# The first three weight units move from SyncE's DMA queue to ScalarE's own

## The chip, the cores and the metric

The kernel runs on all 8 cores of one Trainium2 chip, each with one element of the batch and its own copy of all weights. The metric is the device time in microseconds of the slowest core. Three runs of the kernel before gave 330.75, 330.95 and 331.39 us, a median of 330.95 us. The two dies hold cores 0 to 3 and 4 to 7; nothing is exchanged between cores.

## The reference

```
x  = L0_attn_x                                   # (8, 512, 512) float32
xn = layernorm(x)                                # no gain, no bias
q, k, v = xn @ Wq.T, xn @ Wk.T, xn @ Wv.T        # 16 heads of 128
q, k = rope(q), rope(k)
attn = softmax(causal(q k^T / sqrt(128)))        # 512 x 512 for each head
y1 = (attn v) / 3.0 @ Wo.T
g, u = (xn @ gate_w.T) * gate_s, (xn @ up_w.T) * up_s      # 1408 hidden
y2 = ((silu(g) * u) @ down_w.T) * down_s
return x + y1 + y2
```

## The kernel before

Each core holds its 512 x 512 input as four tiles of 128 rows (x0 to x3, 256 KB each, in `acc`). The weights are cut into 97 units of 128 x 512 float32, 256 KB each, in the order in which they are used (`unit_order`, `UNITS`): unit 0 is the first quarter of the value weights of head group 0, unit 1 the query weights of head 0, unit 2 the key weights of head 0, units 3 to 5 the other three quarters of the value weights, then the rest.

Every product is computed in three passes with float32r operands, a high and a low part of each. So each unit is loaded into a stage (`w_stage`, five buffers; unit 5 goes to `mask`), ScalarE writes its high part to the ring (`split_w`, L755 to L759), and GpSimd or VectorE writes the low part (L906 to L908, L962 to L965). x goes through VectorE's statistics (`statistics`, L1000; `variance`, L1004 and L1006), GpSimd's reciprocal root (`root`, L914), VectorE's `normalise` (L1013), four transposes on TensorE (`transpose_x`, L455), ScalarE's high part (`split_x`, L763) and VectorE's low part (L1019).

Each engine works through its own list in order, and semaphores tie the lists together. What bears on the change is the start:

- SyncE issues all loads, one after another, on one DMA queue: x0, x1, units 0, 1 and 2, x2, x3, units 3, 4 and 5, the cos and sin tables, then the rest. From unit 6 on it waits for a stage to come free. Each load has a semaphore of its own, so the order in which loads land doesn't matter for correctness.
- VectorE: `statistics(0)`, `variance(0)`, `statistics(1)`, `variance(1)`, `normalise(0)`, `normalise(1)`, `split_x(0)`, `split_x(1)`, and then the same for tiles 2 and 3. So even the normalising of tile 0 stands behind the statistics of tile 1, which wait for x1.
- ScalarE: unit 0, `split_x(0)`, unit 1, `split_x(1)`, units 2 and 3, `split_x(2)`, unit 4, `split_x(3)`, unit 5. ScalarE's table load stands ahead of its first ACTIVATE.
- GpSimd: `root(0)`, `root(1)`, then, after both tiles are normalised, the low parts of units 0 and 1, then `root(2)`, `root(3)`.
- TensorE: 24 matmuls on zeros to warm it up (`warm_up(0)`, L450), `transpose_x(0)`, 2 more, `transpose_x(1)`, `first_value_parts(0, HI)` (L501, needs unit 0 and tile 0), 3 more, `first_value_parts(1, HI)` (L501), `first_high(0)` (L461, needs units 1 and 2), and so on. From there TensorE has work in a row.

Of the kernel before, what the change touches and what calls it, by code (L numbers as in the profile page):

```python
# [171 lines left out]
def units_at(point):  # L172
    return [u for u in range(len(UNITS)) if POINT[u] == point]
# [23 lines left out]
def stage_turn(u):  # L197

    return u if u < SPARE_UNIT else u - 1


def staged_before(u):

    turn = stage_turn(u) - STAGES
    return turn if turn < SPARE_UNIT else turn + 1
# [19 lines left out]
def nth(u):  # L225

    return sum(e == LO_ON[u] for e in LO_ON[:u + 1])
# [10 lines left out]
def build(nc, x_dram, w_dram, ffns_dram, down_dram, const_dram, out):  # L238
    x_tiles = x_dram.rearrange("(t p) d -> t p d", p=P)
    out_tiles = out.rearrange("(t p) d -> t p d", p=P)  # L240
    with ExitStack() as ctx:
# [144 lines left out]
        def staged(u):  # L386

            return mask[:] if u == SPARE_UNIT else stage[:, stage_turn(u) % STAGES]

        def landed(u):  # L390

            return w_in[STAGES if u == SPARE_UNIT else stage_turn(u) % STAGES]
# [12 lines left out]
        @block.sync  # L405
        def _(sp):
            def load_x(t):
                sp.dma_start(acc[:, t], x_tiles[t]).then_inc(x_in[t], 16)

            def load_unit(u):  # L410
                if u > SPARE_UNIT:

                    before = staged_before(u)
                    sp.wait_ge(w_lo[LO_ON[before]], nth(before))
                sp.dma_start(staged(u), w_dram[u]).then_inc(landed(u), 16)

            load_x(0)
            load_x(1)
            load_unit(0)
            load_unit(1)  # L420
            load_unit(2)
            load_x(2)
            load_x(3)
            load_unit(3)
            load_unit(4)
            load_unit(5)
            for dst, at in ((cos, C_COS), (sin, C_SIN)):
                sp.dma_start(dst[:], const_dram[:, at:at + T]).then_inc(tables_in, 16)
            for u in range(6, len(UNITS)):
                load_unit(u)  # L430
                if u == FFN0:
                    sp.dma_start(down_s[:], down_dram).then_inc(scales_in, 16)
                    sp.dma_start(gu_s[:], ffns_dram).then_inc(scales_in, 16)
            for t in range(TT):

                for n in [n for n, piece in enumerate(PIECES) if piece[0] == t]:
                    sp.wait_ge(sum_done[n], 1)
                sp.dma_start(out_tiles[t], acc[:, t]).then_inc(sum_out, 16)
            sp.wait_ge(sum_out, 16 * TT)

        @block.tensor
        def _(pe):
# [98 lines left out]
            def scores(s):  # L541
                pe.wait_ge(qk_lo[0], s + 1)
                pe.wait_ge(qk_hi[1], s + 1)
                for bank, tiles in enumerate(SCORE_ORDER):
                    for i in tiles:
                        _, at, width = SCORE_AT[i]
                        if i == 0:

                            both = p_sc[bank][:, at:at + 2 * P].rearrange("p (part n) -> p part n", part=2)
                            for q_part in (LO, HI):  # L550
                                mm = pe.matmul(both, qk[:, 0, q_part, 0:P], qk[:, 1, :, 0:P],  # L551
                                               start=q_part == LO, stop=q_part == HI)
                            continue
                        for q_part, k_part in ((LO, HI), (HI, HI), (HI, LO)):
                            if k_part == LO:
                                pe.wait_ge(qk_lo[1], s + 1)
                            mm = pe.matmul(p_sc[bank][:, at:at + width], qk[:, 0, q_part, i * P:(i + 1) * P],  # L557
                                           qk[:, 1, k_part, 0:width], start=q_part == LO, stop=k_part == LO)
                    mm.then_inc(score_done, 1)

            def transpose_probs(s):
                pe.wait_ge(prob_done, TT * s + TT)
                for bank, tiles in enumerate(SCORE_ORDER):
                    for j in [TT - 1 - i for i in tiles]:
                        _, at, width = PROB_AT[j]
                        for i in range(j, TT):
                            block_at = score_cols(i).start + j * P
                            to = at + (i - j) * P
                            mm = pe.transpose(p_sc[bank][:, to:to + P], probs[:, block_at:block_at + P], ident[:])  # L569
                    mm.then_inc(pt_done, 1)  # L570

            def attend(s):
                g, h = divmod(s, HG)
                pe.wait_ge(v_lo, TT * g + TT)
                if s:

                    pe.wait_ge(y_lo, s)
                first, last = TT - 1 - ORDER[0], TT - 1 - ORDER[-1]
                for bank, tiles in enumerate(SCORE_ORDER):
                    pe.wait_ge(pt_hi, 3 * s + bank + 1)  # L580
                    for j in [TT - 1 - i for i in tiles]:
                        _, at, width = PROB_AT[j]
                        cols = slice(BANK_START[bank] + at, BANK_START[bank] + at + width)
                        for v_part, p_part in ((LO, HI), (HI, HI), (HI, LO)):
                            if p_part == LO:
                                pe.wait_ge(pt_lo, 3 * s + bank + 1)
                            mm = pe.matmul(p_y[:, j * P:], v[:, g % 2, v_part, j, h * DH:(h + 1) * DH],  # L587
                                           probs_t[:, p_part, cols], start=j == first and v_part == LO,
                                           stop=j == last and p_part == LO)
                mm.then_inc(y_done, 1)  # L590
# [163 lines left out]
        def _(act):  # L754
# [60 lines left out]
            def split_units(units):  # L815
                for u in units:
                    split_w(u)

            def low_part_size(i):
# [4 lines left out]
                if n:  # L824
# [2 lines left out]
                nc.scalar.activation(mask[:], w_part(u, LO).bitcast(F32), ACT.Abs,  # L827
                                     accum_out=lo_size[:, i:i + 1]).then_inc(lo_size_act, 1)

            first = units_at(START)  # L830
            split_units(first[0:1])
            split_x(0)
# [439 lines left out]
```

## Time and profile before

| | |
|---|---|
| median of three runs | 330.95 us (330.75 to 331.39) |
| the profiled execution | 331.14 us |
| its span on the slowest core, core 2 | 329.4 us (328.3 to 329.4 over the cores) |
| busy on core 2 | PE 322.7 us (98%), DVE 222.2, ACT 210.2, POOL 171.1 |
| read from HBM | 27.01 MB, 85 GB/s over the span |

The profile is of one execution. Times in it are microseconds from the first instruction of the core; PE is TensorE's matmuls, DVE is VectorE, ACT ScalarE, POOL GpSimd, SP SyncE. The profiled execution took 331.14 us, 1.7 us more than its span: what lies ahead of the first and behind the last instruction.

### The profile page before, as it was taken

Reading aid. Unit: us, or ns where it says so; the run is one execution under the profiler, and the core shown is the slowest. Engines: PE = TensorE matmul, PEld = TensorE weight load, DVE = VectorE, ACT = ScalarE, POOL = GpSimd, SP = SyncE. Lnnn points to the kernel's source line nnn. Section 1 sums busy time; section 2 is a strip of 40 time slices with the busy share of each in tenths; the row PEclk is TensorE's granted clock in tenths of the full one; section 3 lists DMA queues with packets and bytes.
Section 4 is the critical chain, followed back from the end, with each engine's and each line's share of the span. In section 5 each row is a group of like instructions: output and inputs, shape, how many; then the busy total and the mean of one; then the engine's idle time right before and its main releaser. Section 6 shows DMA issues by size and latency. Waiting matters only on the chain.

```text
span 329.4 us, 4884 instructions; the slowest of 8 cores (328.3 to 329.4 us)
## 1 busy us (share of the span) xinstructions
PE 322.7 (98%) x1635; PEld 275.1 (84%) x1635; DVE 222.2 (67%) x477; ACT 210.2 (64%) x457; POOL 171.1 (52%) x179
## 2 busy tenths in 40 slices
PE   8999999999999999999999999999999999999994
PEld 8888888888888888888888888888888878878882
DVE  3777758668966665859565655889999965551343
ACT  2568767779856574868464648798888757652320
POOL 2647555477855445487554446697977541310004
PEclk9999999999999999999999999999999999999999
DMA  7923332023650202136302011456537366000003
GB/s 171 257 83 96 99 64 55 12 64 96 156 133 1 67 0 64 34 96 159 98 0 66 16 50 34 127 126 166 164 104 177 115 175 162 32 0 2 0 1 132
DMA packets 15595, 28.41 MB, mean 86 GB/s; under 512 B 1872, under 2 KB 1872, under 8 KB 15568
## 3 DMA queue, kind: packets, MB, share of 16 engines
q1 hardware_dynamic: 15568, 28.07, 32.4%
q8 instruction: 15, 0.25, 0.3%
q14 instruction: 12, 0.10, 0.1%
HBM read 27.01 MB, written 1.05 MB: 85 GB/s over the span
## 4 chain that ended last, share of the span: by engine, by line
PE 83%; issue 11%; DMA 2%; POOL 2%; ACT 1%; POOLq 0%; SPq 0%; DVE 0%; ACTq 0%; DVEq 0%
PE p_v L234 14%; PE p_q L234 14%; PE p_k L234 14%; PE p_o L234 13%; PE p_y L587 9%; PE p_sc L557 8%; PE p_sc L569 5%; DMA w_stage<-in_w 2%; PE p_sc L551 1%; PE p_y L234 1%; PE p_v L501 1%; PE p_sc L234 1%; PE p_q L461 1%; PE p_k L461 1%; POOL w_ring L908 1%
## 5 line engine op out<-in xcount | busy, mean ns | idle before, releaser
L908 POOL TENSOR_TENSOR w_ring<-w_stage,w_ring 128x512 fp32r<-128x512 f32 x58 | 74.3, 1300 | 52.5 <-ACT w_ring L759 51.8
L926 POOL TENSOR_TENSOR swap<-swap,sin 64x512 f32<-64x512 f32 x32 | 41.2, 1289 | 28.8 <-ACT swap L769 28.7
L759 ACT ACTIVATE w_ring<-w_stage 128x512 fp32r<-128x512 f32 x84 | 48.4, 629 | 10.6 <-DMA w_stage<-in_w 10.4
L921 POOL TENSOR_SCALAR probs<-probs,inv_sum 128x512 f32<-128x512 f32 (+1 forms) x64 | 37.8, 607 | 29.7 <-DVE inv_sum L1044 29.7
L779 ACT ACTIVATE probs<-probs,neg_max 128x512 f32<-128x512 f32 (+1 forms) x64 | 35.3, 555 | 27.3 <-DVE neg_max L1037 27.3
L234 PE MATMUL p_q<-xt,w_ring 128*128 128x512 f32 x204 | 49.6, 391 | 0.0
L234 PE MATMUL p_k<-xt,w_ring 128*128 128x512 f32 x204 | 49.2, 389 | 0.0
L234 PEld LDWEIGHTS p_k<-xt,w_ring 128*128 128x128 f32 x204 | 38.3, 188 | 7.9
L1037 DVE CUSTOM_DVE_ANT_0 probs<-p_sc,mask 128x512 f32<-128x512 f32 (+2 forms) x48 | 24.7, 556 | 28.1 <-PE p_sc L557 28.1
L234 PEld LDWEIGHTS p_q<-xt,w_ring 128*128 128x128 f32 x204 | 37.2, 188 | 7.2 <-issue 0.2
L234 PE MATMUL p_o<-w_ring,y 128*128 128x512 f32 x156 | 38.4, 395 | 0.0
L234 PE MATMUL p_v<-w_ring,xt 128*128 128x512 f32 x144 | 35.9, 398 | 0.0
L587 PEld LDWEIGHTS p_y<-probs_t,v 128*128 128x128 f32 x192 | 31.0, 188 | 3.4 <-DVE probs_t L1058 0.4
L234 PEld LDWEIGHTS p_o<-w_ring,y 128*128 128x128 f32 x156 | 28.4, 188 | 5.4
L587 PE MATMUL p_y<-probs_t,v 128*128 128x512 f32 (+2 forms) x192 | 32.5, 318 | 0.0
L234 PEld LDWEIGHTS p_v<-w_ring,xt 128*128 128x128 f32 x144 | 26.2, 188 | 5.0
L557 PE MATMUL p_sc<-qk 128*128 128x512 f32 (+2 forms) x144 | 28.4, 341 | 0.0
L557 PEld LDWEIGHTS p_sc<-qk 128*128 128x128 f32 x144 | 24.8, 188 | 2.9 <-DVE qk L1058 0.3
L1058 DVE TENSOR_TENSOR probs_t<-p_sc,probs_t 128x384 fp32r<-128x384 f32 (+1 forms) x48 | 27.0, 589 | 0.0
L965 DVE TENSOR_TENSOR w_ring<-w_stage,w_ring 128x512 fp32r<-128x512 f32 x26 | 25.7, 999 | 0.3 <-ACT w_ring L759 0.3
L787 ACT ACTIVATE probs_t<-p_sc 128x384 fp32r<-128x384 f32 (+1 forms) x48 | 23.5, 535 | 0.4
L1048 DVE TENSOR_TENSOR p_q<-p_q,cos 64x512 f32<-64x512 f32 x16 | 11.1, 691 | 16.3 <-ACT swap L769 16.2
(145 smaller groups left out, 514.4 us busy)
## 6 DMA issues: line engine op xcount, KB each, us to landing
w_stage<-in_w SPq DMA_DIRECT2D x96, 256.0 KB, 3.2
acc<-in_x SPq DMA_DIRECT2D x4, 256.0 KB, 4.8
out<-acc SPq DMA_DIRECT2D x4, 256.0 KB, 2.6
mask<-in_w SPq DMA_DIRECT2D x1, 256.0 KB, 9.8
down_s<-in_down_s SPq DMA_DIRECT2D x1, 256.0 KB, 3.7
cos<-in_const SPq DMA_DIRECT2D x1, 128.0 KB, 8.1
sin<-in_const SPq DMA_DIRECT2D x1, 128.0 KB, 9.7
gu_s<-in_ffns SPq DMA_DIRECT2D x1, 11.0 KB, 4.3
```

The source lines that it names most:

```text
L234: mm = pe.matmul(out, w(a), x(b), start=start and i == 0, stop=stop and i == len(passes) - 1)
L557: mm = pe.matmul(p_sc[bank][:, at:at + width], qk[:, 0, q_part, i * P:(i + 1) * P], qk[:, 1, k_part, 0:width], start=q_part == LO, stop=k_ ...
L587: mm = pe.matmul(p_y[:, j * P:], v[:, g % 2, v_part, j, h * DH:(h + 1) * DH], probs_t[:, p_part, cols], start=j == first and v_part == LO, ...
L759: nc.scalar.activation(w_part(u, HI), staged(u), ACT.Copy).then_inc(w_hi, 1)
L779: nc.scalar.activation(probs[:, cols], probs[:, cols], ACT.Exp, bias=neg_max[:, r:r + 1], scale=-1.0, accum_out=row_sum[:, r:r + 1]).then_ ...
L787: nc.scalar.activation(probs_t[:, HI, cols], p_sc[bank][:, 0:width], ACT.Copy).then_inc(pt_hi, 1)
L908: nc.gpsimd.tensor_tensor(w_part(u, LO), staged(u), w_part(u, HI).bitcast(F32), ALU.subtract).then_inc(w_lo["pool"], 1)
L921: nc.gpsimd.tensor_scalar(probs[:, cols], probs[:, cols], inv_sum[:, r:r + 1], 1.0, ALU.mult, ALU.mult).then_inc(prob_done, 1)
L926: nc.gpsimd.tensor_tensor(swap[0:2 * ROT, c], swap[0:2 * ROT, c], sin[:], ALU.mult).then_inc(qk_sin[c], 1)
L965: nc.vector.tensor_tensor(w_part(u, LO), staged(u), w_part(u, HI).bitcast(F32), ALU.subtract).then_inc(w_lo["dve"], 1)
L1037: nc.vector.tensor_tensor_reduce(out=probs[:, score_cols(i)], in0=p_sc[bank][:, at:at + width], in1=added, scale=-SCALE, scalar=3.0e38, op ...
L1058: nc.vector.tensor_tensor(to, bank, hi.bitcast(F32), ALU.subtract).then_inc(signal, 1)
```

## The change

SyncE no longer issues units 0, 1 and 2: its queue has x0, x1, x2, x3 in a row, then unit 3 and the rest as before. ScalarE issues the three units as the first three instructions of its list, on its own queue. The buffers, the semaphores and their counts, and everything else are unchanged.

```diff
@@ -416,9 +416,6 @@
 
             load_x(0)
             load_x(1)
-            load_unit(0)
-            load_unit(1)
-            load_unit(2)
             load_x(2)
             load_x(3)
             load_unit(3)
@@ -827,6 +824,8 @@
                 nc.scalar.activation(mask[:], w_part(u, LO).bitcast(F32), ACT.Abs,
                                      accum_out=lo_size[:, i:i + 1]).then_inc(lo_size_act, 1)
 
+            for u in range(3):
+                act.dma_start(staged(u), w_dram[u]).then_inc(landed(u), 16)
             first = units_at(START)
             split_units(first[0:1])
             split_x(0)
```

## Rows read from the trace of the kernel before

**Rows 1.** Core 2 by stretches: PE, PEld, DVE, ACT, POOL busy, clock, DMA, GB/s.
```profile
0.00:9.00 9.00, 7.29 (x36) 7.00 (x37) 3.67 (x10) 2.86 (x5) 2.92 (x11) 1.00 0.76 189
9.00:30.00 21.00, 20.85 (x123) 18.27 (x122) 15.80 (x33) 13.50 (x26) 11.70 (x12) 1.00 0.58 150
30.00:100.00 70.00, 70.00 (x368) 60.42 (x367) 52.56 (x122) 52.09 (x121) 44.41 (x47) 1.00 0.33 82
```
**Rows 2.** Core 2, chain that ended last, its start: start, us, what.
```profile
1.72 5.68 DMA w_stage<-in_w
...
7.42 0.63 ACT w_ring L759
8.06 0.48 ACT xt L763
...
9.60 0.51 PE p_v L501
```
**Rows 3.** Core 2, timeline of SyncE's issues and of ScalarE: start, us, what.
```profile
0.81 0.86 SPq L408 DMA_DIRECT2D acc<-in_x  x2
1.72 1.37 SPq L415 DMA_DIRECT2D w_stage<-in_w  x3
3.13 0.91 SPq L408 DMA_DIRECT2D acc<-in_x  x2
...
0.81 1.28 ACT L759 ACT_TABLE_LOAD   x1 [0.81 <-PEq L1265]
7.42 0.63 ACT L759 ACTIVATE w_ring<-w_stage 128x512 fp32r<-128x512 f32 x1 [5.33 <-DMA w_stage<-in_w]
```
**Rows 4.** Core 2, x1, unit 0, unit 1, x2: KB, us from issue to landing.
```profile
acc<-in_x SPq DMA_DIRECT2D x1, 256.0 KB, 3.1
w_stage<-in_w SPq DMA_DIRECT2D x1, 256.0 KB, 5.7
w_stage<-in_w SPq DMA_DIRECT2D x1, 256.0 KB, 5.9
acc<-in_x SPq DMA_DIRECT2D x1, 256.0 KB, 6.5
```
**Rows 5.** Core 2 by half microseconds, columns as in Rows 1.
```profile
2.50:3.00 0.50, 0.50 (x4) 0.50 (x4) 0.00 (x0) 0.00 (x0) 0.00 (x0) 1.00 1.17 361
...
5.00:5.50 0.50, 0.50 (x5) 0.50 (x4) 0.48 (x1) 0.00 (x0) 0.50 (x1) 1.00 0.22 12
...
6.50:7.00 0.50, 0.50 (x5) 0.50 (x4) 0.21 (x1) 0.00 (x0) 0.26 (x1) 1.00 0.92 328
```
**Rows 6.** Core 2, timeline of VectorE and GpSimd.
```profile
4.80 0.68 DVE L1000 BATCH_NORM_STATS2 stats<-acc 128x6 f32<-128x512 f32 x1
...
5.81 0.54 DVE L1013 TENSOR_SCALAR probs<-acc,mv,rstd 128x512 f32<-128x512 f32 x1
6.79 0.55 DVE L1013 TENSOR_SCALAR probs<-acc,mv,rstd 128x512 f32<-128x512 f32 x1 [0.45 <-POOL rstd L914]
...
8.20 2.53 POOL L908 TENSOR_TENSOR w_ring<-w_stage,w_ring 128x512 fp32r<-128x512 f32 x2 [1.45 <-ACT w_ring L759]
10.19 0.68 DVE L1000 BATCH_NORM_STATS2 stats<-acc 128x6 f32<-128x512 f32 x1
```
**Rows 7.** Core 5, timeline: statistics(1), transpose_x(0), the second first_value_parts.
```profile
4.90 0.69 DVE L1000 BATCH_NORM_STATS2 stats<-acc 128x6 f32<-128x512 f32 x1
...
6.60 0.63 PE L455 MATMUL p_sc<-ident,probs 128*128 128x128 f32 x4 [0.87 <-DVE probs L1013]
...
8.92 0.50 PE L501 MATMUL p_v<-w_ring,xt 128*128 128x512 f32 x1 [0.16 <-ACT xt L763]
```
**Rows 8.** Timeline of PE: warm-up and value matmul of core 0, then core 6's warm-up.
```profile
4.62 2.12 PE L450 MATMUL p_o<-y 128*128 128x256 f32 x9
...
9.04 0.51 PE L501 MATMUL p_v<-w_ring,xt 128*128 128x512 f32 x1
4.75 0.88 PE L450 MATMUL p_o<-y 128*128 128x256 f32 x6
```
**Rows 9.** Span and mean granted clock of the cores.
```profile
core 0: 328.8 us, clock 0.998
...
core 2: 329.4 us, clock 0.998
...
core 5: 328.5 us, clock 1.000
```

## The prediction

> **What bounds the kernel now.** I read the stretches first: TensorE is busy for 7.29 of the first 9.00 us, for 20.85 of the next 21.00 and for 70.00 of the 70.00 after them [rows 1]. So once its real work has begun nothing absorbs a delay, and a microsecond at the start is a microsecond at the end. The chain that ended last [rows 2] says what sets that start on core 2, the slowest: unit 0 lands at 7.40 (1.72 + 5.68), ScalarE makes its high part, then the high parts of tile 0, unit 1 and tile 1, and the value matmul of tile 1 starts at 9.60. From there it is TensorE alone. That 9.60 is the number that the change can move; I call it the start.
>
> Three things can set it, and the cores show each.
>
> - Unit 0 late: core 2, 9.60 [rows 2].
> - The warm-up: on core 0 the warm-up matmuls run until 4.62 + 2.12 = 6.74 and the start is 9.04 [rows 8]. All cores have them, and while they run at the low clock (core 0) nothing comes earlier than 9.04.
> - The x chain: on core 5 the statistics of x1 begin at 4.90, transpose_x(0) at 6.60 (0.87 idle, for the normalised tile), the start is 8.92 [rows 7]. So the start cannot be earlier than the statistics of x1 plus 8.92 - 4.90 = 4.02 us. On core 2 these begin at 4.80 [rows 6], which alone would allow 8.82.
>
> **What the change removes.** Unit 0 as the last to arrive. It was the third load of the queue, issued at 1.72; now it is the first of its own. On core 2 this frees 9.60 - 9.04 = 0.56 us, down to the warm-up floor, and no more.
>
> **What it adds on ScalarE.** Three DMA issues of 1.37/3 = 0.46 us each [rows 3], 1.4 us in all. The table load of 1.28 us, which stands ahead of the first ACTIVATE, then starts at about 2.2 and not at 0.81 and ends at about 3.5. ScalarE is idle for 5.33 us ahead of its first ACTIVATE [rows 3], and no unit can land before x1 does today (4.35), so it costs nothing. Without that cover it would cost 1.4 us.
>
> **What it moves on SyncE.** x2 is issued at 1.72 and not at 3.13, x3 and all behind them also 1.4 us sooner. But x2 took 6.5 us to land [rows 4], far more than its 256 KB need, so it was waiting for bytes ahead of it, not for its issue. The bytes ahead of x3, unit 3 and what follows are the same as before; x2 is at worst the sixth load again, as before (3.13 + 6.5 = 9.6). VectorE takes up x2 only at 10.19, behind split_x(1) [rows 6]. I cost all this at nothing: the cover is that VectorE is in order behind split_x(1).
>
> **What it adds on the DMA engines: the step that decides.** x1 was the second load and had only x0 ahead of it; it landed at 1.25 + 3.1 = 4.35 [rows 4]. Now ScalarE's queue offers unit 0 and unit 1 at the same times as SyncE's offers x0 and x1. The trace of before has one queue in use by the kernel's loads, so how two share is not shown. The bounds are:
>
> - x1 lands as before, at 4.35, if SyncE's queue is served first or ScalarE's is late.
> - x1 lands as the fourth load, if both share evenly: unit 1 was the fourth and landed at 2.18 + 5.9 = 8.1 [rows 4].
>
> Even sharing has a better case inside it. 361 GB/s were moved between 2.5 and 3.0, 328 between 6.5 and 7.0, but 12 GB/s between 5.0 and 5.5 [rows 5]. Four loads are 1.05 MB; about 0.10 MB had been moved by 2.5, and the remaining 0.95 MB at 361 GB/s take 2.6 us, so 5.1, and some 0.4 us from the last byte to the landing give 5.5. If the dip near 5 us comes from reading the weights for the first time, it lies beside x's bytes now; if it is tied to the time or to all cores loading at once, it hits x1.
>
> I take even sharing, since neither queue has fewer loads waiting, and the middle between 5.5 and 8.1: x1 lands at 6.8, x0 at about 4.4 and not at 3.8.
>
> The Trainium skill ("DMA: Bandwidth & Descriptors", section "Queues, rings and completion order") states that the SyncE and ScalarE queues have one ring each on the same 16 engines, and that an engine takes turns between rings packet by packet. By that rule x1 shares with unit 1 all the way and lands nearly as the fourth load, which speaks against this change; if a queue were served in the order of issue instead, x1 would be the third. No row here shows two queues at work.
>
> **The sum.** Behind x1 on VectorE stand statistics(1), variance(1), and both normalise; behind them GpSimd's root(1), transpose_x(0) and transpose_x(1) on TensorE, both split_x. So the statistics of x1 begin at 6.8, and the start is 6.8 + 4.02 = 10.82 in place of 9.60: 1.2 us later. ScalarE has unit 0 split by then; unit 1, at 8.1 the latest, is split before split_x(1) needs ScalarE at about 6.8 + 3.4 = 10.2; unit 2, at worst as late as 9.6, comes behind it. GpSimd's two low parts begin when both tiles are normalised (6.8 + 2.5 = 9.3) and take 2.53 us [rows 6], to 11.9; root(2) is wanted at about 12.5, since the statistics of x2 also move by 1.2. So they stay hidden, with 0.6 us to spare. Then 329.4 + 1.2 = 330.6 for the span, 331.14 + 1.2 = 332.3 for that execution. The median of before, 330.95, is 0.2 below the profiled execution: 332.2 for the median of the changed kernel.
>
> Other cores lose more (core 0: 10.8 in place of 9.04), yet core 2 has the longest tail beside core 0: 329.4 - 9.60 = 319.8 and 328.8 - 9.04 = 319.8 [rows 9]. So the slowest core stays one of these or one with a late x1.
>
> **The rivals.**
>
> 1. x1 is delayed, but lands by about 6.2, so the start is within 0.66 us of today's on the slow core: 330.6 to 331.6. For it speaks the rate of 361 GB/s and the case of 5.5; against it the dip [rows 5], which every byte behind 0.7 MB met. About 0.2% (0.66 us) is what a measurement of this kernel can tell from no change.
> 2. Faster: x1 lands in time for the warm-up floor, 9.04 - 4.02 = 5.0, since ScalarE's queue starts late or yields, and unit 0 too is earlier. This is the change doing what it can at best. The price is -0.56 us on core 2: 330.4, which is still within 0.2%; to pass it the last execution's slowest core would have to gain over 0.66. It decides at x1 = 5.0: any later and x1 takes unit 0's place. Little in the rows speaks for two queues not disturbing each other while the engines move 361 GB/s with one.
> 3. The late x1 also costs TensorE its clock. On core 6 the last six warm-up matmuls take 0.88 us, on core 0 nine take 2.12, 0.12 and 0.21 us apart [rows 8]: 2.4 and 1.2 GHz. Core 5 was idle for 0.87 us before its transposes and kept the high level; with x1 at 6.8 they begin at 6.8 + 1.7 = 8.5, and that idle time grows to 2.8 us. If TensorE then falls to 1.2 GHz, three to six microseconds of work cost twice: 1.5 to 3 us more, 333.7 to 335.2. Against it: 2 and 3 warm-up matmuls stand between, and core 0 idles little.
>
> **How the numbers follow.** The forecast with a loss of 0.7 to 2.5 us has 0.50; its top is x1 at 8.1, start 12.1, 2.5 later: 333.5. Rival 3 has 0.10. Rival 1 has 0.29, rival 2 has 0.11, of which 0.04 lies over 0.2% faster (several cores gaining at once). So slower 0.60, same 0.36, faster 0.04. The range is 330.5 to 333.9: it leaves out about 0.07 below and 0.08 above.
>
> **What would show it.** In the profile after: two hardware queues, ScalarE's three issues at 0.8 to 2.2, its table load behind them. x1 from issue to landing 5.5 us where it was 3.1, VectorE waiting for x1 ahead of the second BATCH_NORM_STATS2, which starts near 6.8; unit 0 landed by 5; the chain going through x1 and VectorE, no more through w_stage; the value matmul of tile 1 at 10.8. From there each instruction of TensorE the same as before, shifted. If x1 still lands near 4.4, or the start lies near 9.0 to 9.6, the step on the DMA engines is wrong. If TensorE's matmuls from 9 us on are twice as long, rival 3 holds.

## The result, and the profile after

| | before | after |
|---|---|---|
| median of six runs | 330.97 us (330.75 to 331.45) | 334.62 us (334.13 to 335.67) |
| ratio, 95% interval | | 1.0103 (1.0086 to 1.0120) |
| the profiled execution | 331.14 us | 334.13 us |
| span of its slowest core | 329.4 us, core 2 | 332.3 us, core 1 |

The change makes the kernel slower: by 3.65 us between the medians, by 3.4 us by the ratio. The forecast was 1.2 us slower (332.2 us) and a range up to 333.9 us, so the sign was right, and both the time and the range were missed. In some executions of any kernel one die runs slower at a lower granted clock: they are left out of all medians and ratios below, and where every execution was such a one (cores 4 to 7 in the first round of experiments 1 to 4), the spans of cores 0 to 3 are compared instead.

The chain that ended last in the kernel after, its start on core 1 (start, us, what), answers [rows 2]:

```profile
1.25 6.04 DMA acc<-in_x
...
7.31 0.70 DVE stats L999
...
8.40 0.47 DVE probs L1012
...
9.01 1.08 PE p_sc L452 x4
10.09 0.43 PE p_o L447 x2
10.52 0.85 PE p_sc L452 x4
...
12.44 0.43 PE p_v L498
12.86 0.85 PE p_q L458 x4
```

The chain no longer begins with a weight unit but with x1, which took 6.04 us to land. The start (the value matmul of tile 1) went from 9.60 on core 2, and 9.25 on core 1, to 12.23 on core 1 by its timeline; the chain shows only the last 0.43 us of that matmul, from 12.44. And look at TensorE's own pieces: the first four transposes take 1.08 us, where core 5 before took 0.63 [rows 7]. The stretches of core 1, with the columns of [rows 1], say why:

```profile
9.00:14.00 5.00, 5.00 (x22) 4.80 (x23) 3.13 (x7) 2.75 (x5) 3.00 (x4) 0.50 0.97 265
14.00:18.00 4.00, 4.00 (x29) 3.78 (x29) 2.48 (x7) 0.90 (x2) 2.46 (x3) 0.90 0.37 124
30.00:60.00 30.00, 30.00 (x159) 25.98 (x159) 22.44 (x59) 22.07 (x51) 17.91 (x18) 1.00 0.29 80
```

The granted clock is 0.50 from 9 to 14 us, the lower of TensorE's two levels (1.2 GHz). Over these 5 us the column reads 0.50 to 0.71 on seven of the eight cores, so each of them was at the low level for part of the time or all of it; on core 3 alone it reads 1.00. In the kernel before it was 1.00 on all.

The timeline of core 1 shows the idle time before the fall and what the engines did, beside [rows 6]:

```profile
0.81 1.37 ACTq L828 DMA_DIRECT2D w_stage<-in_w  x3
0.81 1.80 SPq L408 DMA_DIRECT2D acc<-in_x  x4
1.25 4.57 PE L447 MATMUL p_o<-y 128*128 128x256 f32 x24 [1.25 <-DVE y L1109]
2.20 1.28 ACT L756 ACT_TABLE_LOAD   x1 [2.20 <-issue]
4.42 0.63 ACT L756 ACTIVATE w_ring<-w_stage 128x512 fp32r<-128x512 f32 x1 [0.93 <-DMA w_stage<-in_w]
7.31 0.69 DVE L999 BATCH_NORM_STATS2 stats<-acc 128x6 f32<-128x512 f32 x1 [1.98 <-DMA acc<-in_x]
9.01 1.08 PE L452 MATMUL p_sc<-ident,probs 128*128 128x128 f32 x4 [3.18 <-DVE probs L1012]
...
12.23 0.63 PE L498 MATMUL p_v<-w_ring,xt 128*128 128x512 f32 x1
```

Unit 0 is there at 4.42 and ScalarE splits it at once, but TensorE can't use it: it waits for tile 0, whose normalising stands behind x1 on VectorE. TensorE idles for 3.18 us. Over the cores of the changed kernel the statistics of x1 begin at 6.51 to 7.72; before, at 4.51 to 5.22.

Laying the start times of the 1635 matmuls of the two traces side by side shows that the rest is only shifted: on core 1 the 24th matmul and all before it start within about 0.1 us of before, the first transpose 2.7 us later, the 51st matmul 4.0, the 81st 3.83, and from there the difference stays at 3.83 us for more than 1100 matmuls. It ends at 3.55. So of the 3.83 some 3.0 stand already at the start (9.25 to 12.23), and the rest is lost behind it, while the clock is low.

### The profile page after: what moved, and what is told of

Its sections match the earlier page's. It is cut to its first block, busy times and chain, and to the rows that moved or that the text cites. A ratio compares the mean times of both kernels' runs of the same rounds, so it can differ in the third digit from the quotient of the medians.

```text
span 332.3 us, 4884 instructions; the slowest of 8 cores (330.3 to 332.3 us)
## 1 busy us (share of the span) xinstructions
PE 323.5 (97%) x1635; PEld 276.4 (83%) x1635; DVE 222.3 (67%) x477; ACT 210.8 (63%) x457; POOL 171.1 (51%) x179
## 3 DMA queue, kind: packets, MB, share of 16 engines
HBM read 27.01 MB, written 1.05 MB: 84 GB/s over the span
## 4 chain that ended last, share of the span: by engine, by line
PE 83%; issue 11%; DMA 2%; POOL 2%; DVE 1%; ACT 0%; POOLq 0%; SPq 0%; ACTq 0%; DVEq 0%
PE p_v L234 14%; PE p_q L234 13%; PE p_k L234 13%; PE p_o L234 13%; PE p_y L584 9%; PE p_sc L554 8%; PE p_sc L566 5%; DMA acc<-in_x 2%; PE p_sc L548 1%; PE p_y L234 1%; PE p_q L458 1%; PE p_k L458 1%; PE p_y L498 1%; PE p_sc L234 1%; PE p_v L498 1%
```

## The experiments

The first round of experiments 1 to 4 ran together. For it I compare the spans of cores 0 to 3: their mean over the executions, and the mean of the slowest of the four. The kernel before has 328.6 and 329.1 there. Each of the four was then run again.

**1. More warm-up in the changed kernel.**

```diff
-WARM_UPS = [24, 2, 3]
+WARM_UPS = [40, 2, 3]
```

> The changed kernel with 40 warm-up matmuls ahead of transpose_x(0) in place of 24, so that TensorE's idle time between the warm-up and the transposes is some 2 us shorter. Theory A (the loss is two terms, x1 late and TensorE's clock fallen in the idle time): the granted clock stays 1.0 from 9 to 14 us on nearly all cores, the value matmul of tile 1 starts 4.0 us after the second statistics as on core 5 before, and the time is 332.6 to 333.4, so 1.2 to 2.0 under the changed kernel. Theory B (the late x1 is the whole loss): 334.3 to 334.9, no change.

Measured 330.25 and 331.0. The changed kernel's six executions elsewhere have 331.25 and 332.7 on these cores. It was then run again beside the changed kernel itself:

> The changed kernel with 40 warm-up matmuls in place of 24, once more, now beside the changed kernel itself. Theory A (late x1, and clock): 1.0 to 2.0 us under the changed kernel, granted clock 1.0 from 9 to 14 us. Theory B (no term for the clock): no difference.

> The changed kernel again, beside the two that follow and the one with 40 warm-up matmuls. All theories: 2.9 to 4.0 us over the kernel before.

Changed kernel 334.52 us, ratio 1.0113 (1.0095 to 1.0131); with 40 warm-up matmuls 332.99 us, ratio 1.0069 (1.0049 to 1.0089), the kernel before 330.88. Core 1 with 40 warm-up matmuls, timeline:

```profile
7.97 0.69 DVE L999 BATCH_NORM_STATS2 stats<-acc 128x6 f32<-128x512 f32 x1 [0.96 <-DMA acc<-in_x]
9.66 0.63 PE L452 MATMUL p_sc<-ident,probs 128*128 128x128 f32 x4 [0.76 <-DVE probs L1012]
11.99 0.50 PE L498 MATMUL p_v<-w_ring,xt 128*128 128x512 f32 x1 [0.16 <-ACT xt L760]
```

The stretch from 9 to 14 us of the same core, columns of [rows 1]:

```profile
9.00:14.00 5.00, 4.14 (x28) 3.58 (x29) 3.72 (x9) 2.65 (x5) 3.58 (x4) 1.00 0.96 264
```

x1 is as late as ever (7.97), but the idle time ahead of the transposes is 0.76 us, the clock stays at 1.00 on all eight cores, the four transposes take 0.63 and not 1.08, and the start is 11.99 - 7.97 = 4.02 us behind the statistics, the number that core 5 gave before the change. So theory A holds: of 3.6 us lost on this chip, 334.52 - 332.99 = 1.5 is the clock and 332.99 - 330.88 = 2.1 the late x1.

**2. One queue, the interleaved order.**

```diff
             load_x(0)
+            load_unit(0)
             load_x(1)
-            load_unit(0)
             load_unit(1)
-            load_unit(2)
             load_x(2)
+            load_unit(2)
             load_x(3)
```

> All loads on SyncE's queue, in the order x0, unit 0, x1, unit 1, x2, unit 2, x3, then as before. Nothing is issued by ScalarE. Theory A (what counts is how many bytes stand ahead of x1): x1, third in the one queue, lands about when unit 0 did before, 6.0 to 7.7 us, and the time is 332.3 to 334.3. Theory C (the second queue itself costs: ScalarE's issues, the later table load, two rings on an engine): x1's place alone costs little and the time is 330.7 to 331.4.

> One queue, order x0, unit 0, x1, unit 1, x2, unit 2, x3, once more on another chip. Theory A: x1 at 6.5 to 7.5 us as in the first run, 2.5 to 3.8 us over the kernel before, as the changed kernel. Theory C: no more than 0.5 over.

The first run: 331.15 and 332.1 on cores 0 to 3. The second: 334.05 us against 330.9, ratio 1.0090 (1.0072 to 1.0108). x1's statistics begin at 5.9 to 7.7 us. Core 6 of the second run:

```profile
3.50 0.69 DVE L1000 BATCH_NORM_STATS2 stats<-acc 128x6 f32<-128x512 f32 x1 [2.30 <-DMA acc<-in_x]
...
7.67 0.69 DVE L1000 BATCH_NORM_STATS2 stats<-acc 128x6 f32<-128x512 f32 x1 [3.08 <-DMA acc<-in_x]
...
12.61 0.63 PE L501 MATMUL p_v<-w_ring,xt 128*128 128x512 f32 x1
```

One weight unit ahead of x1, without any second queue, costs some 3 of the 3.65 us, late x1 and low clock together (five of the eight cores had the low clock between 9 and 14 us). Theory C, that ScalarE's issues, the later table load or the second ring are what costs, falls for the bulk.

**3. Only unit 0 on ScalarE's queue.** SyncE has x0, x1, units 1 and 2, x2, x3.

> Only unit 0 moves to ScalarE's queue; SyncE's has x0, x1, units 1 and 2, x2, x3, and so on as before. Theory A with even sharing packet by packet: x0 and unit 0 share, x1 comes through as the third load, as in the kernel with one queue and x1 third, so x1 lands at 5.3 to 7.3 us and the time is 331.5 to 333.5. Theory C: same as the changed kernel but for two issues, 333 to 334.

> Only unit 0 on ScalarE's queue, once more. Theory A, by the first run's landings (x1 at 5.9 to 7.3): 2.0 to 3.0 us over the kernel before, less than the changed kernel by 0.5 to 1.5.

First run 330.4 and 331.5 on cores 0 to 3; second 333.6 us, ratio 1.0079 (1.0055 to 1.0104), 2.7 us over and 1 under the changed kernel. x1's statistics begin at 5.39 on the best core and 7.64 on the worst, the starts lie between 9.40 and 12.54. The dose is smaller, the loss too, and the cores spread more.

**4. x1 on ScalarE's queue, beside x0.**

```diff
             load_x(0)
-            load_x(1)
...
+            act.dma_start(acc[:, 1], x_tiles[1]).then_inc(x_in[1], 16)
             first = units_at(START)
```

> The kernel before with x1 alone issued by ScalarE, as its first instruction; SyncE's queue has x0, units 0, 1 and 2, x2, x3, then as before. Only x0 and x1 share at the start, then x1 and unit 0. Theory A: x0 and x1 both land by 4.4 to 5, unit 0 at 6 to 7.5, the start stays at 9.0 to 9.6, the time is 330.6 to 331.3. Theory C: ScalarE's issue and its later table load cost even here, 332 or more.

> x0 on SyncE's queue and x1 on ScalarE's, both first, once more. In the first run x0 and x1 landed together, on two cores near 4.2 and on two near 5.8. Theory A with the cliff at 4.5 us (a landing that slips past it waits 1 to 2 us for the dip to end): some cores slip in every execution, so 1.5 to 3.0 us over the kernel before. Without the cliff: 0.3 to 0.5, which is what x0's later landing is worth.

I had hoped for no loss: 329.85 and 331.9 on cores 0 to 3, then 333.96 us, ratio 1.0090 (1.0072 to 1.0108). In the second run four cores have x0 at 4.1 to 4.3 us and four at 5.9 to 6.7, and nothing between. On the first four the start is 9.15 to 9.36, as early as before, with ScalarE's issue in place, so that issue isn't what costs. The times from issue to landing of core 0, then of core 3 (x1, x0):

```profile
acc<-in_x ACTq DMA_DIRECT2D x1, 256.0 KB, 3.6
acc<-in_x SPq DMA_DIRECT2D x1, 256.0 KB, 3.4
acc<-in_x ACTq DMA_DIRECT2D x1, 256.0 KB, 6.1
acc<-in_x SPq DMA_DIRECT2D x1, 256.0 KB, 5.9
```

Loads issued together on the two queues land together, 0.2 us apart. And there is a cliff: an x0 that is not through by about 4.5 us lands 1.5 to 2.5 us later, not a few tenths. The dip of [rows 5] lies there. In the changed kernel it lies at the same time, as core 1 shows from 3 to 4 and from 4.5 to 5.5 us:

```profile
3.00:4.00 1.00, 1.00 (x7) 1.00 (x7) 0.00 (x0) 0.49 (x1) 0.00 (x0) 1.00 0.98 375
...
4.50:5.50 1.00, 1.00 (x10) 1.00 (x10) 0.76 (x3) 0.55 (x1) 0.09 (x1) 1.00 0.20 31
```

There the first packets of the weights started at 2.2 us, so the dip is not the first reading of the weights.

**5. Fewer warm-up matmuls in the kernel before**, 8 in place of 24.

> The kernel before with 8 warm-up matmuls ahead of transpose_x(0) in place of 24; the loads are untouched. It measures the clock term by itself. Theory A: TensorE idles from 3 to 6.5 us, so the matmuls from the transposes on run at the low clock at first (granted clock about 0.5 for some microseconds from 9 us on), and with the landings of before the time is 1.0 to 2.0 us over the kernel before. Theory B: the low clock costs little at the start since the data are late anyway: within 0.5 us of the kernel before.

331.56 us against 330.88, ratio 1.0021 (0.9998 to 1.0044): 0.7 us, with no loss inside the interval. Theory A had said 1.0 to 2.0, so its price for the clock doesn't carry over, though its mechanism is there. Core 0, TensorE:

```profile
10.23 1.05 PE L461 MATMUL p_q<-xt,w_ring 128*128 128x256 f32 x4
11.08 0.86 PE L461 MATMUL p_k<-xt,w_ring 128*128 128x256 f32 x4
11.78 0.39 PE L501 MATMUL p_y<-w_ring,xt 128*128 128x512 f32 x1
12.01 0.40 PE L501 MATMUL p_v<-w_ring,xt 128*128 128x512 f32 x1
12.24 0.64 PE L461 MATMUL p_q<-xt,w_ring 128*128 128x256 f32 x4
```

Four query matmuls take 1.05 us, and 0.64 two microseconds later. Here the low level ends at 11.5 us, in the changed kernel on core 1 at 14.8; and part of the slow work ahead of 9 us lies in time in which TensorE would have waited for unit 0. The start times of the matmuls, laid beside those of the kernel before, bear this out: once the clock is up they are 1.34 us late on core 5, where x set the start (8.92 before), and only 0.34 on core 7, where unit 0 was the last to arrive (9.87 before). So what the low clock costs depends on what else TensorE would have waited for.

**6. Issues held back in the kernel before**: SyncE waits for x1 to land before it issues x3 and what follows.

> The kernel before, but SyncE waits for x1 to land before it issues x3 and what follows, so that fewer loads are outstanding around 4.5 us. It asks what the dip of the transfers at 4.5 to 5.5 us is. Theory D (the dip comes of many loads issued ahead): it vanishes, unit 0 lands before 6.2 us on all cores, 0.2 to 0.6 us faster than the kernel before. Theory E (the dip comes at that time whatever is queued): the rate from 4.5 to 5.5 us stays under 150 GB/s, unit 0 lands at 6.0 to 7.7, and the time is within 0.5 us of the kernel before.

331.29 us, ratio 1.0011 (0.9984 to 1.0038). Unit 0 lands at 6.0 us on core 2, and at 6.8 to 7.1 on cores 0, 5 and 7; core 2 moves 39 GB/s from 4 to 5 us and 354 from 5 to 6, core 0 246 from 4.5 to 5.5:

```profile
4.00:5.00 1.00, 1.00 (x6) 1.00 (x6) 0.93 (x4) 0.00 (x0) 0.01 (x1) 1.00 0.52 39
5.00:6.00 1.00, 1.00 (x9) 0.94 (x7) 0.93 (x4) 0.01 (x1) 0.56 (x2) 1.00 1.00 354
```

These two lines are core 2's. So the dip moves and weakens on some cores but doesn't go, and no time is gained. Theory D falls as stated. E is not clean either, since five of the eight cores were over 150 GB/s from 4.5 to 5.5 us (170 to 246). What causes the dip stays open.

**7. ScalarE waits for x0 before it issues its three units.**

```diff
+            act.wait_ge(x_in[0], 16)
             for u in range(3):
                 act.dma_start(staged(u), w_dram[u]).then_inc(landed(u), 16)
```

> The changed kernel, but ScalarE waits for x0 to land (about 3.8 us) before it issues units 0, 1 and 2 on its queue, so that x1 has SyncE's queue and the engines to itself. Two queues, ScalarE's three issues and its late table load all stay. Theory A (the harm is what shares with or stands ahead of x1): x1 lands at 4.3 to 4.8 as before, unit 0 (issued at 3.9) at 6.5 to 8.5, the granted clock stays high, and the time is 0 to 1.5 us over the kernel before. Theory C (ScalarE's issues, its table load or the second ring cost by themselves): 2.5 us or more over.

338.34 us, ratio 1.0220 (1.0197 to 1.0243): 7.4 us over, the largest loss of all, outside what theory A allowed and inside what theory C did. x1 was safe: its statistics begin at 4.5 to 5.2 on every core. A had also said that the clock would stay high. It did not: from 9 to 14 us the column reads 0.58 to 0.88 on the eight cores, while TensorE waits for unit 0. The chain of core 0 is

```profile
4.05 10.06 DMA w_stage<-in_w
14.11 0.02 issue
14.13 0.63 ACT w_ring L756
```

Unit 0, first on its own queue, took 10.06 us. By 4.05 SyncE had issued x2, x3 and units 3, 4 and 5. The queues from 2 to 8.5 us on core 0 (packets, MB, share of the engines) hold SyncE's alone:

```profile
q1 hardware_dynamic: 821, 1.51, 96.9%
```

The first packet of ScalarE's queue, q10, starts at 8.6 to 8.8 us on cores 0 to 3, when 1.5 to 1.7 MB of the 1.8 MB issued ahead of it on SyncE's queue had been moved. So its own queue gave this load no turn ahead of what was issued earlier on the other one, except for the last of it. That left open the three readings that the next expectations call F, G and H, and experiments 8 and 9 ask for them.

**8. ScalarE right behind x1** (it waits for `const_set`, at 1.45 us), and **9. late but without a backlog** (as 7, and SyncE waits for x1 to land before it issues x2).

> The changed kernel, but ScalarE waits for GpSimd's constants (set at about 1.45 us) before it issues its three units, so that SyncE has issued x0 and x1 by then. Theory F (loads of both queues are served in the order of issue, and interleave only where they are issued at the same time): x1 lands at 4.3 to 4.9 as before, unit 0 shares with x2 and lands at 7 to 8.3, the start lies at 9.3 to 10.5, the time 0.2 to 1.2 us over the kernel before. Theory G (an engine takes turns between the two queues whatever was issued first): unit 0 overtakes x1's tail at once, x1 lands at 5.5 or later on most cores, 2 us or more over.

> As the kernel in which ScalarE waits for x0, but SyncE issues only x0 and x1 until x1 has landed, so that no load but x1 is outstanding when unit 0 is issued at about 3.9 us. Theory F: unit 0 lands 2.5 to 4 us after its issue, at 6.5 to 8, in place of 11 to 14 us, and the time is 0 to 1.5 us over the kernel before. Theory H (a queue of ScalarE that starts late is slow by itself): unit 0 takes 7 us or more again, and the time is 5 us or more over.

Behind x1: 333.88 us, ratio 1.0086 (1.0048 to 1.0123). In 1.9 to 3.5 us core 1 moves only SyncE's queue, then both (the first line is of that stretch, the other two of 3.5 to 5):

```profile
q1 hardware_dynamic: 224, 0.43, 84.1%
...
q10 hardware_dynamic: 128, 0.25, 79.2%
q1 hardware_dynamic: 98, 0.17, 61.5%
```

ScalarE's first packet starts at 3.6 to 4.1 us on cores 0 to 3, when 1.6 to 1.9 of SyncE's loads have been moved, though it was issued at 1.5: the order of issue again. Yet x1's statistics begin at 4.5 to 4.8 on four cores and at 5.8 to 6.2 on the other four. In the profiled execution the starts are 9.0 to 10.4. The landings of x1 fit theory F on half the cores, G's on the other half, and the time is above F's. Part of that time is no longer x1's: on core 7, the slowest of the profiled execution, x1's statistics begin at 4.51, but TensorE waits for unit 2, and its clock falls behind that (0.79 from 9 to 14 us):

```profile
12.14 1.22 PE L458 MATMUL p_k<-xt,w_ring 128*128 128x256 f32 x4 [1.44 <-ACT w_ring L756]
```

Before, these key matmuls started at 10.68 on that core.

Late without a backlog: 333.57 us, ratio 1.0068 (1.0042 to 1.0095). Unit 0 of core 0, from issue to landing:

```profile
w_stage<-in_w ACTq DMA_DIRECT2D x1, 256.0 KB, 2.9
```

2.9 us in place of 10.1, and 4.0 on core 7; theory H falls. The loss goes from 7.4 to 2.5 us, though ScalarE's three issues, its late table load and the second queue are all still there, so theory C does not account for the 7.4. The time is still over F's range: ScalarE's other units and unit 3 now come late in their turn (on core 7, again the slowest, the key matmuls wait 0.80 us for unit 2 and start at 12.08; on core 0 unit 3's high part begins at 13.74, and at 11.15 before). None of the versions beats the kernel before.

## Why the prediction was wrong

- **What bounds the kernel, and that nothing absorbs a delay at the start:** right. The shift of 3.83 us on core 1 stands unchanged through more than a thousand matmuls. On core 0 it is 3.34 us and drops to 2.6 near 255 us.
- **ScalarE's issues and the later table load cost nothing:** right. Three issues of 1.37 us, table load at 2.20, first ACTIVATE at 4.42 with 0.93 idle ahead of it.
- **x2, x3 and the later units, GpSimd's two low parts:** hidden, as forecast.
- **The deciding step, even sharing:** right in its outcome for this change, while its reason is doubtful. From 2 to 4 us core 1 moves 168 packets of SyncE's queue and 144 of ScalarE's. The Trainium skill's rule ("DMA: Bandwidth & Descriptors", section "Queues, rings and completion order") that an engine takes turns between rings agrees with those counts. But each unit was issued within 0.01 us of an x tile (0.81, 1.25 and 1.72 us), so loads begun in the order of issue would give the same counts. Experiments 7 and 8 speak for the order of issue: on core 0 of experiment 7 a load issued behind a backlog on the other queue had its first packet 4.5 us after its issue, when most of that backlog had gone. Where the rule would have saved unit 0, the measurement decides.
- **The x chain of 4.02 us:** right at the full clock (4.02 on core 1 with 40 warm-up matmuls), 4.92 at the low one (core 1 of the changed kernel, 7.31 to 12.23).
- **The first failed term, x1's landing at 6.8 and a start 1.2 us later.** I took the middle of 5.5 to 8.1 and put it on one core. The time is that of the slowest of eight, and with the clock kept (40 warm-up matmuls) the latest core had x1 at 7.97 and the start at 11.99 (core 1), where the latest start before was 9.87 (core 7): 2.1 us, and 2.1 in the medians. No core of the changed kernel had x1's statistics before 6.5, so none came near the low end of 5.5; that the dip of experiment 4 is the reason is likely but not shown, since no run removed the dip. x0, put at about 4.4, was late too: its statistics begin at 5.3 to 6.3 on four cores, and on core 0 x0 and not x1 is what VectorE waited for (core 0, timeline):

```profile
6.26 0.69 DVE L999 BATCH_NORM_STATS2 stats<-acc 128x6 f32<-128x512 f32 x1 [5.06 <-DMA acc<-in_x]
...
7.44 0.69 DVE L999 BATCH_NORM_STATS2 stats<-acc 128x6 f32<-128x512 f32 x1
```

- **The second failed step, the clock as a rival with a chance of 0.10.** I named it, with the idle time that it follows from, and priced it at 1.5 to 3 us. It belonged in the sum: the forecast itself put 2.8 us of idle time ahead of the transposes, three times what any row showed the clock to survive. Seven cores of eight fell, and it is worth 1.5 us, the lower end of that price.

The sum had 1.2 us; the runs showed 2.1 and 1.5, together the 3.6 us of experiment 1's second run (3.65 in the first comparison).

## What to carry to other kernels

A second DMA queue brought no bandwidth here (375 GB/s on core 1 from 3 to 4 us with two, 361 with one in [rows 5]): loads issued together on two queues share the rate, so the load that the first work waits for should have nothing issued beside or ahead of it. When a cost is bounded from both sides and the metric is the slowest of eight cores, take the slow end and not the middle. When a change lets TensorE idle at the start for longer than the profile has shown it to survive, count the low clock into the sum; 16 more warm-up matmuls covered it here.

## What the runs showed of the hardware

- Shortly after the start the transfers of every core dip for a moment. In the profiles of the two kernels and of experiments 5 to 9 and the second runs of 1 to 4 (96 cores) each core has a half microsecond between 4.0 and 6.5 us in which it moves at most 168 GB/s, on 75 of them between 4.5 and 5.5 us, whatever is loaded and on which queue; core 1 of the changed kernel goes from 375 GB/s to 31. In experiment 4 an x0 that ended ahead of it landed at 4.1 to 4.3 us, one that didn't at 5.9 or later; in the changed kernel core 6 had x0 at 5.3. The cause wasn't found.
- Loads of SyncE's and ScalarE's queues were begun roughly in the order of issue: with x0 and x1 ahead, ScalarE's first packet started at 3.6 to 4.1 us though it was issued at 1.5 (experiment 8), with seven loads ahead at 8.6 to 8.8 though issued at 3.9 to 4.2 (experiment 7). Loads issued at the same time interleaved (168 and 144 packets in 2 us).
- In the changed kernel TensorE was idle for 2.03 to 3.18 us ahead of the transposes, and on seven of eight cores it fell to the low clock; core 3, idle for 2.10 us, kept the high one. So did cores idle for 1.29 us (core 6 before), for 1.61 us (core 0 in the changed kernel's second profile, the other seven of which fell), for 0.76 and 1.78 us (cores 1 and 3 with 40 warm-up matmuls) and for 2.01 us (core 4 in experiment 3's second run). In that run core 3, idle for 1.67 us, fell. So the idle time ahead of the transposes alone does not decide it.
- The clock column does not show the low level that a program starts in. With 8 warm-up matmuls it reads 1.00 from 9 to 14 us, while four matmuls take 1.05 us at its beginning and 0.64 later.
